# Two graph-transformer layers on one core: order of the attention's transfers, pacing of a split on GpSimd, and two smaller moves

**Profile.** One profiled execution on the slowest core, in us unless ns is written; L12 is line 12 of the kernel. 1 busy time (PEld: TensorE's weight loads), 2 busy tenths in 40 slices (PEclk: granted clock), 3 DMA queues, 4 the chain that ended last, 5 costly groups with the idle time before them and its releaser, 6 DMA issues. The chain is left out here.

```text
span 3204.8 us, 48729 instructions
## 1 busy us (share of the span) xinstructions
PE 2861.2 (89%) x18246; PEld 2562.7 (80%) x18246; DVE 2225.4 (69%) x3810; ACT 1452.9 (45%) x2233; POOL 571.2 (18%) x464
## 2 busy tenths in 40 slices
PE   4999998888999989789999699878999988899895
PEld 4899997787888989779989332368999987898884
DVE  7565642765852555689676789757788868897685
ACT  5464653233123323356233489423546523563355
POOL 2677884200000200122000120000000001220000
PEclk9999999998999999989999799879999999999997
DMA  9433325785213457798430242155111179983401
GB/s 291 82 50 60 50 15 139 238 222 125 78 46 90 129 154 226 191 194 159 109 72 14 46 101 43 56 165 137 46 44 33 33 194 251 192 157 96 99 1 50
DMA packets 281178, 358.81 MB, mean 112 GB/s; under 512 B 118548, under 2 KB 195989, under 8 KB 280868
## 3 DMA queue, kind: packets, MB, share of 16 engines
q1 hardware_dynamic: 190308, 263.97, 30.1%
q0 software_dynamic: 90688, 92.43, 15.1%
HBM read 275.95 MB, written 76.81 MB: 110 GB/s over the span
## 5 line engine op out<-in xcount | busy, mean ns | idle before, releaser
L229 POOL DMA_INDIRECT adj_d<-edge_val,edge_off x160 | 333.9, 2087 | 117.0 <-DMA adj_d<-edge_val,edge_off 50.2
L2320 PE MATMUL gat00att_ops<-gat00att_h,gat00att_p 125*125 x1600 | 186.5, 279 | 32.9 <-DVE gat00att_p L2297 20.2
L2320 PEld LDWEIGHTS gat00att_ops<-gat00att_h,gat00att_p 125*125 125x125 f32 x1600 | 183.0, 192 | 36.7 <-issue 36.7
L2320 PE MATMUL gat10att_ops<-gat10att_h,gat10att_p 125*125 x1600 | 186.4, 280 | 20.4 <-DVE gat10att_p L2297 12.9
L2320 PEld LDWEIGHTS gat10att_ops<-gat10att_h,gat10att_p 125*125 125x125 f32 x1600 | 184.0, 196 | 23.4 <-issue 23.2
L756 ACT ACTIVATE xn_room<-perf_wide,perf_lnm 125x384 f32<-125x384 f32 (+2 forms) x228 | 114.1, 621 | 159.9 <-PE perf_wide L640 86.8
L3354 DVE TENSOR_TENSOR expert_gel<-expert_gel,wT 128x2500 f32<-128x2500 f32 x64 | 171.8, 2752 | 15.5 <-ACT expert_gel L3338 15.5
L1599 PE MATMUL fc_ops<-fc_w_hi,fc_x_lo 128*125 128x384 f32 x480 | 163.7, 341 | 14.0 <-DVE fc_w_lo L1653 12.9
L3338 ACT ACTIVATE expert_gel<-expert_hps,first_b 128x1250 f32<-128x1250 f32 x128 | 166.2, 1304 | 8.8 <-PE expert_hps L3303 7.5
L1599 PE MATMUL fc_ops<-fc_w_lo,fc_x_hi 128*125 128x384 f32 x480 | 162.9, 339 | 0.0
L1392 PE MATMUL fc_ps<-y_lo,fc_w_hi 128*128 128x512 f32 (+1 forms) x432 | 155.4, 360 | 8.4 <-DVE fc_w_lo L1440 8.4
(11 more groups left out here) (545 smaller groups left out, 8160.0 us busy)
## 6 DMA issues: line engine op xcount, KB each, us to landing
fc_w<-in_L_mix_fc_w SPq DMA_DIRECT2D x96, 384.0 KB, 3.6
gat00att_e<-logs_d POOLq DMA_DIRECT2D x32, 546.9 KB
gat10att_e<-logs_d POOLq DMA_DIRECT2D x32, 546.9 KB, 5.7
adj_d<-edge_zero POOLq DMA_DIRECT2D x22, 546.9 KB, 14.4
gat00proj_adj<-adj_d POOLq DMA_DIRECT2D x20, 546.9 KB
edge_keys<-keys_d SPq DMA_DIRECT2D x20, 437.5 KB
hidden<-shift_d SPq DMA_DIRECT2D x16, 546.9 KB
sh<-shift_d SPq DMA_DIRECT2D x16, 546.9 KB
```

The lines of the kernel that those rows point to most:

```text
L229: edges.nc.gpsimd.indirect_dma_start(out=edges.adj_flat[u].rearrange("(n a) -> n a", a=1), out_offset=bass.IndirectOffsetOnAxis(ap=edges.o ...
L2320: ins = pe.matmul(ops[0:TP, u, b, t * w:(t + 1) * w], p[:, pos[s] % PR, (t0 + t) * TP:(t0 + t + 1) * TP], h[:, s, bass.ds(hd, 1), :], star ...
```

**Starting point.**

- time, median of 3: 3205.17 us
- the profiled execution: its own time / its span: 3207.53 us / 3204.8 us
- TensorE matmul busy: 2861.2 us, 89%
- VectorE busy: 2225.4 us, 69%
- ScalarE busy: 1452.9 us, 45%
- GpSimd busy: 571.2 us, 18%
- mean granted TensorE clock: 0.951
- data moved by DMA: 358.81 MB, mean 112 GB/s

**Reference program.**

```python
def gat_layer(x, W, att_src, att_dst, bias, src, dst, heads, out_ch, concat):   # 8 heads, then 1
    h = (x @ W.T).reshape(n, heads, out_ch)
    e = leaky_relu(einsum(h, att_src)[src] + einsum(h, att_dst)[dst], 0.2)
    ex = exp(e - segment_max(e, dst)[dst])
    alpha = ex / (segment_sum(ex, dst)[dst] + 1e-16)
    out = segment_sum(alpha[:, :, None] * h[src], dst)        # 20000 edges, 1250 nodes
...
x = x + gelu(ln(x) @ fc1_w + fc1_b) @ fc2_w + fc2_b           # 768 -> 3072 -> 768
...
z = einsum('nd,sdr->nsr', x, P)                               # 8 sets of 16
topv, topi = top_k(einsum('nsr,smr->nsm', z, C), 4)           # of 64 experts
h = gelu(einsum('nsr,nskrh->nskh', z, W1[sidx, topi]) + b1g)
```

**Modification.** In the 8-head attentions the sync queue loads the shift rows of head 2 and 3 before any weights of the next stage; the weights follow in pairs of blocks from head 4 on, then the bias and attention rows. The loop is unrolled. In `fc2` the split of W1 is made in 20 pieces (12 copies, 8 subtractions), each let go by a number of finished weight steps, with the load at step 4 (before: 20) and the store at step 56 (before: 50). In the router the three roundings of z to bfloat16 go from GpSimd to ScalarE, after tiles 1, 3 and 5. In the second layer's projection the counts are loaded as six tiles with a semaphore each (the four logged tiles are left away), and the attention waits for each where it is first used; the wait at the stage's end goes.

```diff
+class PlainCounts:
+    def __init__(self, nc, name, tiles, counts_d):
+        self.tiles, self.counts_d = tiles, counts_d
+        self.loaded = {s: new_semaphore(nc, f"{name}_counts_ld{s}") for s in PLAIN}
+    def load(self, sp):
+        for s in PLAIN:
+            move_rows(sp, self.tiles[:, s, :], tokens(self.counts_d)[:, s, :], self.loaded[s])
...
 def proj_stage(...)
-                for to, src_d in ahead:
-                    move_rows(sp, to, src_d, ahead_ld)
+                if counts is not None:
+                    counts.load(sp)
...
-                if ahead:
-                    sp.wait_ge(ahead_ld, 32 * len(ahead))
...
 def fc2_stage(...)
-                    if i == 20:
+                    if i == 4:
                         expert_parts.load(sp)
-                    if i == 50:
+                    if i == 56:
                         expert_parts.store(sp)
...
-                expert_parts.make(pool)
+                expert_parts.make(pool, lambda eng, n: eng.wait_ge(w_split, 6 + 2 * n))
...
 def gat_attend_stage(...)
-                ahead.load(sp)
-                def next_rows(hd, u):
+                def next_rows(hd):
                     sp.wait_ge(u_done, (hd - 1) * NT)
-                    load(hd, u)
-                next_rows(2, 0)
-                next_rows(3, 1)
+                    load(hd, hd % 2)
+                next_rows(2)
+                next_rows(3)
                 store(0, 0)
-                with sp.Fori(1, heads // 2 - 1) as i:
-                    next_rows(i * 2 + 2, 0)
-                    store(i * 2 - 1, 1)
-                    next_rows(i * 2 + 3, 1)
-                    store(i * 2, 0)
+                for hd in range(4, heads):
+                    next_rows(hd)
+                    ahead.load_weights(sp, (2 * hd - 8, 2 * hd - 7))
+                    store(hd - 3, (hd - 3) % 2)
+                ahead.load_rows(sp)
                 store(heads - 3, 1)
                 store(heads - 2, 0)
...
+                            if counts is not None and isinstance(hd, int) and hd == 0:
+                                dve.wait_ge(counts.loaded[s], 32)
...
 class ExpertParts
+    PIECES = 4
+    def make(self, pool, pace):
         tiles = self.w1[:].rearrange("p (m hh j) -> p j hh m", hh=2, j=EJ)
+        step, done = EJ // self.PIECES, 0
         pool.wait_ge(self.w1_ld, 16)
         for k in range(3):
+            to = self.pieces[:, k, :].rearrange("p (j hh m) -> p j hh m", hh=2, j=EJ)
+            for n in range(self.PIECES):
+                js = slice(n * step, (n + 1) * step)
+                pace(pool, done)
+                done += 1
+                if k:
+                    pool.wait_ge(self.less, (k - 1) * self.PIECES + n + 1)
+                pool.tensor_copy(to[:, js], tiles[:, js]).then_inc(self.split, 1)
+            for n in range(self.PIECES if k < 2 else 0):
+                js = slice(n * step, (n + 1) * step)
+                pace(pool, done)
+                done += 1
+                pool.wait_ge(self.split, k * self.PIECES + n + 1)
+                pool.tensor_tensor(tiles[:, js], tiles[:, js], to[:, js], ALU.subtract).then_inc(self.less, 1)
...
 def router_stage(...)
                 pool.wait_ge(z_kept, 3)
-                for k in range(3):
-                    nc.gpsimd.tensor_copy(zp[:, k, :], zT[:] if k == 0 else zr[:]).then_inc(z_split, 1)
+                for k in range(2):
                     pool.wait_ge(z_split, k + 1)
-                    if k < 2:
-                        steps_done.done(nc.gpsimd.tensor_tensor(zr[:], zT[:] if k == 0 else zr[:], zp[:, k, :], ALU.subtract))
-                        steps_done.wait()
+                    nc.gpsimd.tensor_tensor(zr[:], zT[:] if k == 0 else zr[:], zp[:, k, :], ALU.subtract).then_inc(z_less, 1)
...
+                def split_latent(k):
+                    if k:
+                        act.wait_ge(z_less, k)
+                    else:
+                        act.wait_ge(z_kept, len(CHUNKS))
+                    act.copy(zp[:, k, :], zT[:] if k == 0 else zr[:]).then_inc(z_split, 1)
...
+                    if t in (1, 3, 5):
+                        split_latent(t // 2)
```

More of the change, by code:

```diff
@@ L1029, in __init__, with proj_stage @@
         self.tiles, self.stored = tiles, new_semaphore(nc, f"{name}_late_st")
-def proj_stage(nc, name, ident, attn_d, w_d, bias_d, xn_d, x_d, sum_d, eps, gain, shift, yT, ahead=(), more_shift_d=None,
+def proj_stage(nc, name, ident, attn_d, w_d, bias_d, xn_d, x_d, sum_d, eps, gain, shift, yT, counts=None, more_shift_d=None,
                shift_of=None, first=None, late=None):
@@ L1079, in proj_stage @@
         normed, sum_ready, stored = S.sem("normed"), S.sem("sum_ready"), S.sem("stored")
-        ahead_ld = S.sem("ahead_ld")
         def turned_a(t):
@@ L2125, in head, with gat_attend_stage @@
         self.finish(dve, hd, u)
-def gat_attend_stage(nc, name, ident, adj, heads, width, a_s08, a_s02, shift_d, out_d, h_d, ahead, logs_d, first, late=None, sums=None):
+def gat_attend_stage(nc, name, ident, adj, heads, width, a_s08, a_s02, shift_d, out_d, h_d, ahead, logs_d, first, late=None, sums=None, counts=None):
     per = width
@@ L2155, in gat_attend_stage @@
             S.sems.extend(sums.stored)
+        if counts is not None:
+            S.sems.extend(counts.loaded.values())
         u_done, e_done, p_done, p_used = (S.sem(s) for s in ("u_done", "e_done", "p_done", "p_used"))
@@ L2179, in store @@
                     sp.wait_ge(o_kept, hd * NT + 3 * NT)
-                    move_rows(sp, tokens(out_d)[:, :, bass.ds(hd * per, per)], o[u][:], o_st[u])
+                    move_rows(sp, tokens(out_d)[:, :, hd * per:(hd + 1) * per], o[u][:], o_st[u])
                 for t in range(NT):
@@ L2346, in low_parts, with load_weights, load_rows @@
         return self.sb(ctx, "w_lo", [128, self.kb_n, D], F32R)
[L2348 to L2351, removed]
+    def load_weights(self, sp, blocks):
+        for kb in blocks:
+            if kb < self.kb_n:
+                sp.dma_start(self.w[:, kb, :], self.from_d[1][kb * 128:(kb + 1) * 128, :]).then_inc(self.w_ld, 16)
+    def load_rows(self, sp):
+        bias_d, _, asrc_d, adst_d = self.from_d
         move_rows(sp, self.bias[:], row_bcast(bias_d, TP), self.rows_ld)
@@ L2994, in load @@
         sp.dma_start(self.w1[:], self.w1_d.rearrange("s r n -> (s r) n")).then_inc(self.w1_ld, 16)
-    def make(self, pool):
+    PIECES = 4
+    def make(self, pool, pace):
         tiles = self.w1[:].rearrange("p (m hh j) -> p j hh m", hh=2, j=EJ)
-        def piece(k):
-            return self.pieces[:, k, :].rearrange("p (j hh m) -> p j hh m", hh=2, j=EJ)
+        step, done = EJ // self.PIECES, 0
         pool.wait_ge(self.w1_ld, 16)
         for k in range(3):
-            if k:
-                pool.wait_ge(self.less, k)
-            pool.tensor_copy(piece(k), tiles).then_inc(self.split, 1)
-            if k < 2:
-                pool.wait_ge(self.split, k + 1)
-                pool.tensor_tensor(tiles, tiles, piece(k), ALU.subtract).then_inc(self.less, 1)
+            to = self.pieces[:, k, :].rearrange("p (j hh m) -> p j hh m", hh=2, j=EJ)
[12 more added lines that the diff above has]
+                pool.tensor_tensor(tiles[:, js], tiles[:, js], to[:, js], ALU.subtract).then_inc(self.less, 1)
     def store(self, sp):
-        sp.wait_ge(self.split, 3)
+        sp.wait_ge(self.split, 3 * self.PIECES)
         sp.dma_start(self.parts_d.rearrange("k p n -> p k n"), self.pieces[:]).then_inc(self.stored, 16)
@@ L3068, in router_stage @@
         turned, w_kept = S.sem("turned"), S.sem("w_kept")
-        z_split, pchain = S.sem("z_split"), S.sem("pchain")
+        z_split, z_less = S.sem("z_split"), S.sem("z_less")
         parts_st, g2_st, parts_ld, w_ld = (S.sem(s) for s in ("parts_st", "g2_st", "parts_ld", "w_ld"))
@@ L3105, in _ @@
             def _(pool):
-                steps_done = Chain(pool, pchain)
                 pool.wait_ge(z_kept, 3)
-                for k in range(3):
-                    nc.gpsimd.tensor_copy(zp[:, k, :], zT[:] if k == 0 else zr[:]).then_inc(z_split, 1)
+                for k in range(2):
                     pool.wait_ge(z_split, k + 1)
-                    if k < 2:
-                        steps_done.done(nc.gpsimd.tensor_tensor(zr[:], zT[:] if k == 0 else zr[:], zp[:, k, :], ALU.subtract))
-                        steps_done.wait()
+                    nc.gpsimd.tensor_tensor(zr[:], zT[:] if k == 0 else zr[:], zp[:, k, :], ALU.subtract).then_inc(z_less, 1)
             @block.tensor
@@ L3879, in gps_two_layers @@
             a_s08, a_s02 = (sb(graph, f"{s}_1", [TP, 8, NT]) for s in ("a_s08", "a_s02"))
+            plain_counts = PlainCounts(nc, "gat10att", counts, counts_d)
             late = LateStore(nc, "proj1", sb(graph, "late1", [TP, 2, D]))
@@ L3882, in gps_two_layers @@
             proj_stage(nc, "proj1", ident, attn_d, inp["L1_mix_W_proj"], inp["L1_mix_b_proj"], xn_d, x2_d, sum_d,
```

(4 more changed lines are left out.)

**Forecast.** VectorE was taken to bound the attentions and TensorE fc2. The terms 14 + 8 + 9 + 2 + 1 = 34 us, nearly all on the path, took 3205 to 3171 us, range 3155 to 3188.

**Effect.** New time over old: 0.9862, so faster.

| | before | after |
|---|---|---|
| time, median | 3210.57 us (4 runs, 3202.74 to 3226.05) | 3168.83 us (4 runs, 3159.46 to 3174.88) |
| ratio | | 0.9862, 95% interval 0.9814 to 0.9909 |
| the profiled execution: its own time / its span | 3207.53 / 3204.8 us | 3159.46 / 3157.6 us |
| mean granted TensorE clock | 0.951 | 0.955 |

The change makes the kernel about 42 us faster by the medians, 44 us by the ratio. In a second comparison, beside its parts, it gave a ratio of 0.9837 (0.981 to 0.9865). They are read off the starts of the first and the last matmul on the tiles named, in all thirteen traces of this study (the whole change has two).

What follows compares the result with a forecast made beforehand.

Steps and rivals of the forecast that it cites:

- Attentions, 14 and 8 us forecast: First and second attention: head 2's rows put first in the sync queue, weights spread over heads 4 to 7; about 14 and 8 us.
- nearly all of that back: Attentions: VectorE, and the stage with it, regains nearly all its idle 15.8 and 8.6 us on shift rows; about 14 and 8.
- fc2, 9 us forecast: fc2: GpSimd's unbroken expert-matrix split holds up VectorE's subtractions; twenty paced pieces should fit VectorE's idle time; about 9 us.
- the one gap of 10.1 us: fc2: of TensorE's 12.9 us waiting for the low part of the weights, 10.1 us came at once.
- Cutting and pacing: fc2: twenty pieces, each let go by two further steps, should fit into VectorE's idle time; about 9 us together.
- its scaling: fc2: the 20 pieces, scaled from the profile's rows 3, take about 17 us in all.
- Router, the roundings on ScalarE, 2 us: Router: ScalarE takes GpSimd's three roundings, VectorE is held up less, pieces stored later but before the stage ends; about 2 us.
- Counts by tile, 1 us: End of the projection: no wait for the counts, six tiles loaded for ten; perhaps 1 us.
- The strongest way to a slower kernel: Pieces meet VectorE's subtractions throughout fc2, weight pairs delay later heads' rows by head 2's gain; nothing comes back, 3222 us.
- Its second half: Attentions, in the slower case: the weight pairs push later heads' rows late by what head 2 has gained.
- The close chances near 1%: Whole kernel: faster by over 1% (below 3173 us) 0.56, within 1% 0.41, slower by over 1% 0.03; fc2 stall decides.

**Why the prediction was right.**

The prediction was 3171 us from 3205, by a sum of 34 us. Measured were 3168.83 from 3210.57 us, 42 us between the medians, and 48 us in a second comparison. The direction and the two main causes were right, the attentions' queue order and the split in `fc2`; the sizes were low. That 3171 us lies only 2 us from the measured time is partly luck: the gain was 8 to 14 us larger than forecast, and the kernel before was measured 5 us slower than the 3205 us it was taken from.

The main cause is in the attentions. Before, the sync queue loaded the next stage's whole weight matrix and broadcast rows (4.4 MB in the first attention, 3.5 MB in the second) ahead of the shift rows of head 2. In the first the issue of the weights alone took 20.97 us, in both the rows were waited for until some 30 us after their own issue, and VectorE, which bounds these stages, stood idle for 15.8 and 8.6 us. (That it bounds them shows in the middle of the first attention after the change, from 1322 to 1480 us, where VectorE is busy for 156.1 of the 158 us and TensorE for 149.5.) With only the order of that queue changed the kernel took 29.6 us less (ratio 0.9908, 0.9886 to 0.9929), and the two stages 17.1 and 8.7 us less.

- **Attentions, 14 and 8 us forecast.** Over all the runs the stages fell by about 17 and 10 us. The step that was too small is "nearly all of that back". In the first all of the 15.8 us came back, and 1.5 us of TensorE's busy time with it: in the 10 us after VectorE got its rows the granted clock had been 0.50, TensorE's lower level, and that of the whole stage went from 0.95 to 0.98. In the second the 8.6 us came back; the rest of its 10 us is not resolved, since kernels with the old order differ there by 4.5 us among themselves (204.6 to 209.1).
- **fc2, 9 us forecast.** The cause, GpSimd's unbroken split of the expert matrix, was right, though it had been inferred only: five instructions held VectorE for 25 us, one instruction of VectorE passing for each of GpSimd's, and a subtraction of 0.94 us took up to 6.18 us. With only the split changed the kernel took 15 us less (ratio 0.9953, 0.9937 to 0.997), and `fc2` 14.5. The term was mis-sized because it counted the one gap of 10.1 us with a discount. TensorE's waits on VectorE fell by 12.0 us (14.0 to 2.0), and the matmuls' busy time by 2.4 us (256.0 to 253.6), their granted clock having been 0.77 in the 10 us behind the gap.
- **Cutting and pacing.** The prediction priced them as one, twenty pieces each let go by two weight steps, and did not say that either alone does it. Twenty pieces back to back gave a stage of 254.8 us, five unbroken instructions far apart 254.9, both together 254.7. By its scaling the pieces would take about 17 us (its own rows give 16); they took 27.6 us, and the unbroken split 24.1, which changed nothing in the outcome.
- **Router, the roundings on ScalarE, 2 us.** The transposes are 1.3 us shorter, with VectorE busy for 1.3 us less, about 1 us net; with this part alone the kernel took 3215.0 against 3213.1 us, no difference in time.
- **Counts by tile, 1 us.** 2 to 3 us, in the step from the projection into the attention; not resolved by the time of the kernel with this part alone (3210.15 against 3213.1 us).
- **The strongest way to a slower kernel** was that the pieces meet VectorE all through fc2 and that the pairs delay later heads' rows. Neither happened: no wait on shift rows is left, and TensorE's idle time in fc2 is 2.0 us. Its second half has something in it, though: with all weights at once behind head 3's rows a stretch of 5.5 us came back in the first attention.
- **The close chances near 1%.** The prediction gave 0.56 to a gain over 1% and 0.41 to one within 1%, and left it to the fc2 gap. With the queue order alone the ratio is 0.9908, its interval on both sides of 0.99; with the whole change it is 0.9862 and 0.9837 in the two comparisons, and the first interval still reaches 0.9909.

The parts add: 17 + 10 + 14.5 + 1 + 2.5 = 45 us by the traces, against 42 and 48 us between the medians.

**What to carry to other kernels.**

Put on a queue first what the bounding engine needs next, however small, and whatever the next stage needs in portions behind it; the queue's own timeline shows what is issued in front, and the time from issue to landing what is still under way: rows issued only 0.9 us later cost 8.6 us here. If GpSimd does arithmetic beside VectorE, count its instructions and not only their sum: VectorE passed one two-input instruction for each, so long instructions in a row starved it, and cutting them or setting them apart was each enough, with VectorE busy for about half of the stage. Gaps of 10 and 15 us on TensorE cost more than their own length here; read the granted clock behind a gap and add that to the sum.

**What the runs showed of the hardware.**

- GpSimd's cast of 128x2048 elements (3.98 us) and its subtraction (5.75 us) hold a VectorE instruction with two inputs in SBUF until they end: 0.94 us became 6.18, and with pieces of 128x512 about 1.9. The Trainium skill, page "SBUF — State Buffer", section "SBUF: two separate sides", says that VectorE and GpSimd share a pair of ports under an exclusive lock which the first to start keeps for the whole instruction. The trace agrees. With work waiting on both the two took turns, one instruction each, in the burst of five and in that of twenty.
- Instructions with one input were not held. During GpSimd's cast from 1804.63 to 1806.20 us in the router of before, eight of VectorE's took their usual 1.10 us, while a two-input one ahead of them was stretched from 0.69 to 3.00 us by GpSimd's subtraction from 1802.02 to 1804.56 us:

```profile
1802.11 3.00 DVE L3221 SCALAR_TENSOR_TENSOR router_e<-router_less,router_e 125x512 f32<-125x512 f32 x1 [1.26 <-ACT router_e L3162]
1805.04 1.10 DVE L3202 MAX8 router_top<-router_raw 125x8 f32<-125x64 f32 x8
```

- Behind the gap of 10.12 us matmuls of 128x384 started 0.32 us apart instead of 0.17 to 0.18, that is at the lower of TensorE's two clock levels (1.2 for 2.4 GHz); the granted clock from 1130 to 1140 us was 0.77.
- The issue of a DMA is not always cheap for the queue that makes it: eight issues of 384 KB took 20.97 us together while 240 GB/s were moving, 2.6 us each, against 0.4 us at the start of the stage. Each of these transfers landed 24 to 31 us after its issue.
